# Attention with the division behind the products with V, formed per batch for four heads, and the mask added by a TensorE matmul

### What does this kernel compute?

```python
qkv = qkv.reshape(Bn, Nn, 3, H, HEAD_DIM).transpose(2, 0, 3, 1, 4)
q, k, v = (qkv[0], qkv[1], qkv[2])
mask = jnp.where(adj == 0, -jnp.inf, 0.0)
scores = jnp.einsum('bhid,bhjd->bhij', q, k) / np.sqrt(HEAD_DIM) + mask
attn = jax.nn.softmax(scores, axis=-1)
out = jnp.einsum('bhij,bhjd->bhid', attn, v)
```

### Which lines change?

The mask is the first term of the score accumulation in PSUM, a product of the identity with the mask. VectorE takes a plain maximum of both heads from PSUM, ScalarE's Exp reads PSUM, and the transposes take undivided values. The order of the units is batch, pair of heads, half. The reciprocals of the sums are formed per batch for four heads, spread over the 32 features of each head, transposed on TensorE, and copied to `att_out` by ScalarE; VectorE multiplies the products with V by them. The products with V are formed once per batch, heads in turn. The copies of the transposes are shared: three of eight on ScalarE, five on VectorE.

```diff
-        pr = lambda j: ring[:, j % 4, :]
-        pt = lambda j: ring[:, 4 + j % 4, :]
+        pr = lambda j: ring[:, j, :]
+        pt = lambda j: pts[:, j, :]
...
-        EXP_LAG, NORM_LAG, TURN_LAG, TURN_COPY_LAG, AV_LAG = 1, 2, 4, 4, 6
+        rc_r = lambda b, r: ring[:, 12, (2 * b + r) * P:(2 * b + r + 1) * P]
+        def parts(j):
+            return j // 2 % 2, j // 4, j % 2
+        EXP_LAG, TURN_LAG, RC_LAG, AV_LAG, RC_COPY_LAG, OUT_LAG = 1, 3, 2, 5, 6, 7
+        ACT_TURNS = (1, 4, 6)
...
 # VectorE
-                            ins = dve.tensor_tensor_reduce(pr(j0)[:, h * N:(h + 1) * N], bank[3 + j0 % 2][:, h * N:(h + 1) * N],
-                                                           mbias[:, j0 % 2, h, :], -1.0, -NEG, ALU.add, ALU.min,
-                                                           den[:, j0, h:h + 1])
+                        dve.tensor_reduce(den[:, j0, 0:2], bank[3 + j0 % 2][:, :].rearrange("p (h n) -> p h n", h=2),
+                                          AX_X, ALU.max, negate=True).then_inc(s["mx"], 1)
...
-                            ins = dve.tensor_scalar(pr(j1)[:, h * N:(h + 1) * N], pr(j1)[:, h * N:(h + 1) * N],
-                                                    den[:, j1, 4 + h:5 + h], None, ALU.mult)
+                        for r in range(2):
+                            one = den[:, 4 * b + r:4 * b + r + 3:2, 2:4].rearrange("p x (h o) -> p x h o", o=1)
+                            ins = dve.reciprocal(rc_r(b, r).rearrange("p (x h c) -> p x h c", x=2, h=2),
+                                                 one.to_broadcast([P, 2, 2, DH]))
...
+                    if w and w[2] not in ACT_TURNS:
+                        dve.tensor_copy(pt(j2), bank[5 + j2 % 2][:, :]).then_inc(s["tp_d"], 1)
...
+                        dve.tensor_tensor(o, bank[2][:, b * N:(b + 1) * N], o, ALU.mult).then_inc(s["av_c"], 1)
 # ScalarE
-                            ins = act.activation(pr(j0)[:, h * N:(h + 1) * N], pr(j0)[:, h * N:(h + 1) * N], ACT.Exp,
-                                                 scale=-1.0, bias=den[:, j0, h:h + 1],
-                                                 accum_out=den[:, j0, 2 + h:3 + h])
+                            ins = act.activation(pr(j0)[:, h * N:(h + 1) * N],
+                                                 bank[3 + j0 % 2][:, h * N:(h + 1) * N], ACT.Exp,
+                                                 bias=den[:, j0, h:h + 1], accum_out=den[:, j0, 2 + h:3 + h])
...
+                        act.activation(att_out[:, cols(t3, W)][:, b * N:(b + 1) * N], bank[7][:, b * N:(b + 1) * N],
+                                       ACT.Copy).then_inc(s["rc_c"], 1)
 # TensorE
-                            pe.wait_ge(s["mx"], 8 * t0 + (j0 - 1))
+                            pe.wait_ge(s["ex"], 8 * t0 + (j0 - 1))
                         o = bank[3 + j0 % 2]
+                        mm(o[:, :], identb[:, :], mbias[:, r].rearrange("p a n -> p (a n)"), True, False)
...
-                        pe.wait_ge(s["nrm"], 8 * t2 + (j2 + 1))
+                        pe.wait_ge(s["ex"], 8 * t2 + (j2 + 1))
...
-                        for h in range(2):
-                            c = DH * (2 * hp + h)
-                            for m in range(NB):
-                                ins = mm(bank[7 - 5 * u3][c:c + DH, b * N + r * P:b * N + (r + 1) * P],
-                                         vr(u3)[:, (b * NB + m) * D + c:(b * NB + m) * D + c + DH],
-                                         pt(j3)[:, (h * NB + m) * P:(h * NB + m + 1) * P], m == 0, m == NB - 1)
+                        for r in range(2):
+                            ins = pe.transpose(bank[7][:, b * N + r * P:b * N + (r + 1) * P], rc_r(b, r), ident[:, :])
...
+                        for m in range(NB):
+                            for head in range(HEADS):
+                                hp, h = head // 2, head % 2
+                                x = pts[:, 4 * b + 2 * hp:4 * b + 2 * hp + 2, (h * NB + m) * P:(h * NB + m + 1) * P]
+                                ins = mm(bank[2][head * DH:(head + 1) * DH, b * N:(b + 1) * N]
+                                         .rearrange("c (r n) -> c r n", r=2),
+                                         vr(u3)[:, (b * NB + m) * D + head * DH:(b * NB + m) * D + (head + 1) * DH],
+                                         x, m == 0, m == NB - 1)
```

More of the change, by code:

```diff
@@ L174, in build_program @@
                                        ("hs_lo", [P, 5, 512], F32R))
-        att_out, stk, spl = stage(("att_out", [P, TOK], F32), ("stk", [P, 2, 2, HEADS, 512], F32R),
-                                  ("spl", [P, 2, 4, 512], F32R))
+        att_out, stk, spl, pts = stage(("att_out", [P, TOK], F32), ("stk", [P, 2, 2, HEADS, 512], F32R),
+                                       ("spl", [P, 2, 4, 512], F32R), ("pts", [P, 8, 512], F32))
         vv_hi, vv_lo, e_hi, e_lo = stage(("vv_hi", [P, TOK], F32R), ("vv_lo", [P, TOK], F32R),
@@ L191, in build_program @@
         names += ["xs_a", "q_pe", "k_pe", "v_pe", "q_hi", "k_hi", "q_lo", "k_lo", "v_c", "stk00", "stk01", "stk10", "stk11", "s_done",
-                  "max_on", "mx", "ex", "tp", "tp_c", "av", "rc", "nrm", "av_c"]
+                  "mx", "ex", "tp", "tp_a", "tp_d", "av", "rc", "rc_t", "rc_c", "av_c"]
         names += ["xs_e", "xqv", "xq_c", "xv_c", "xq_l", "xv_l", "z_done", "z_c", "lr", "e_done", "e_c",
@@ L213, in build_program, with turned @@
         xs_r = lambda u: ring[:, 8 + u, :]
-        pr = lambda j: ring[:, j % 4, :]
-        pt = lambda j: ring[:, 4 + j % 4, :]
+        pr = lambda j: ring[:, j, :]
+        pt = lambda j: pts[:, j, :]
         vr = lambda u: ring[:, 10 + u, :]
-        Q_AT, K_AT, V_AT, OUT_AT, V_COPY_AT = 0, 1, 3, 5, 6
-        EXP_LAG, NORM_LAG, TURN_LAG, TURN_COPY_LAG, AV_LAG = 1, 2, 4, 4, 6
+        rc_r = lambda b, r: ring[:, 12, (2 * b + r) * P:(2 * b + r + 1) * P]
+        def parts(j):
+            return j // 2 % 2, j // 4, j % 2
+        Q_AT, K_AT, V_AT, V_COPY_AT = 0, 1, 3, 6
+        EXP_LAG, TURN_LAG, RC_LAG, AV_LAG, RC_COPY_LAG, OUT_LAG = 1, 3, 2, 5, 6, 7
+        ACT_TURNS = (1, 4, 6)
+        def turned(j, by_act):
+            n = sum(i in ACT_TURNS for i in range(j + 1))
+            return n if by_act else j + 1 - n
+        N_ACT = len(ACT_TURNS)
+        N_DVE = 8 - N_ACT
         def unit(t, u, j, lag, total):
@@ L365, in stack @@
                     if h % 2 == 0 and past(t, 2):
-                        sp.wait_ge(s["s_done"], 8 * t + (4 * (h // 2) - 12))
+                        sp.wait_ge(s["s_done"], 8 * t + (2 * (h // 2) - 10))
                     for r, (q, w) in enumerate(((0, 2), (0, 3), (1, 2), (1, 3))):
@@ L686, in attend @@
-                        ins.then_inc(s["mx"], 1)
-                    w = unit(t, u, j, NORM_LAG, T)
-                    if w:
+                        dve.tensor_reduce(den[:, j0, 0:2], bank[3 + j0 % 2][:, :].rearrange("p (h n) -> p h n", h=2),
+                                          AX_X, ALU.max, negate=True).then_inc(s["mx"], 1)
+                    w = unit(t, u, j, RC_LAG, T)
+                    if w and w[2] % 4 == 3:
                         t1, _, j1 = w
+                        b = j1 // 4
@@ L690, in attend @@
                         dve.wait_ge(s["ex"], 8 * t1 + (j1 + 1))
-                        dve.reciprocal(den[:, j1, 4:6], den[:, j1, 2:4]).then_inc(s["rc"], 1)
-                        dve.wait_ge(s["rc"], 8 * t1 + (j1 + 1))
-                        for h in range(2):
-                            ins = dve.tensor_scalar(pr(j1)[:, h * N:(h + 1) * N], pr(j1)[:, h * N:(h + 1) * N],
-                                                    den[:, j1, 4 + h:5 + h], None, ALU.mult)
-                        ins.then_inc(s["nrm"], 1)
@@ L697, in attend @@
[L697 to L701, removed]
+                        if past(t1, 1):
+                            dve.wait_ge(s["rc_t"], 2 * t1 + (b - 1))
+                        for r in range(2):
+                            one = den[:, 4 * b + r:4 * b + r + 3:2, 2:4].rearrange("p x (h o) -> p x h o", o=1)
+                            ins = dve.reciprocal(rc_r(b, r).rearrange("p (x h c) -> p x h c", x=2, h=2),
+                                                 one.to_broadcast([P, 2, 2, DH]))
@@ new lines, in attend @@
+                        ins.then_inc(s["rc"], 1)
+                    w = unit(t, u, j, TURN_LAG, T)
+                    if w and w[2] not in ACT_TURNS:
+                        t2, _, j2 = w
+                        dve.wait_ge(s["tp"], 8 * t2 + (j2 + 1))
+                        if past(t2, 1):
+                            dve.wait_ge(s["av"], 2 * t2 + (j2 // 4 - 1))
+                        dve.tensor_copy(pt(j2), bank[5 + j2 % 2][:, :]).then_inc(s["tp_d"], 1)
+                    w = unit(t, u, j, OUT_LAG, T)
@@ L702, in attend @@
+                    if w and w[2] % 4 == 3:
+                        t3, _, j3 = w
+                        b = j3 // 4
```

(83 more changed lines are left out.)

### Where does the old version spend its time?

The page is one execution under the profiler, slowest core; times in us unless marked ns, Lnnn a source line. Parts: engine busy times, 40 slices in busy tenths (PEclk is TensorE's granted clock), DMA queues, the critical chain, the costliest instruction groups (busy, mean ns, idle before and its releaser), DMA issues.

```text
span 952.0 us, 17738 instructions
## 1 busy us (share of the span) xinstructions
PE 868.2 (91%) x5328; PEld 665.6 (70%) x5328; DVE 715.9 (75%) x1935; ACT 666.4 (70%) x1502; POOL 61.4 (6%) x98
## 2 busy tenths in 40 slices
PE   5998798988999899999967779999999989898996
PEld 4663337887778799987842247777777764898996
DVE  6348795766798887786579769999999986456674
ACT  2557495555988777775546669999999979443486
POOL 1000001110001010000001000000000000112111
PEclk9998999999999999999989979999999999998899
DMA  3260001000000000000000077667667620000022
GB/s 100 77 221 28 0 0 45 1 0 2 22 1 1 23 1 1 1 1 1 1 0 0 10 168 159 141 146 163 139 139 170 138 46 0 1 1 0 23 67 89
DMA packets 42913, 50.60 MB, mean 53 GB/s; under 512 B 6384, under 2 KB 24944, under 8 KB 42352
## 3 DMA queue, kind: packets, MB, share of 16 engines
q1 hardware_dynamic: 41440, 49.57, 21.4%
q10 hardware_dynamic: 1296, 0.42, 0.2%
q0 software_dynamic: 128, 0.00, 0.0%
HBM read 12.21 MB, written 4.19 MB: 17 GB/s over the span
## 4 chain that ended last, share of the span: by engine, by line
PE 70%; DVE 15%; ACT 6%; issue 5%; SPq 1%; DMA 1%; DVEq 0%; ACTq 0%
PE bank L1029 65%; PE bank L1237 5%; DVE ring L608 2%; ACT hl_hi L886 2%; DVE ring L667 1%; ACT y_hi L906 1%; DVE ring L683 1%; DVE hl_lo L653 1%; DVE ring L643 1%; DVE X L570 1%; DVE hl_hi L651 1%; ACT ring L867 1%; DVE ring L631 1%; DVE ring L669 1%; SPq L368 1%
## 5 line engine op out<-in xcount | busy, mean ns | idle before, releaser
L929 ACT ACTIVATE ring<-bank,bl 128x512 f32<-128x512 f32 (+1 forms) x252 | 154.3, 650 | 58.6 <-PE bank L1029 57.9
L947 ACT ACTIVATE ring<-ring,den 128x256 f32<-128x256 f32 x256 | 127.5, 501 | 17.3 <-DVE den L683 17.2
L683 DVE CUSTOM_DVE_ANT_0 ring<-bank,mbias 128x256 f32<-128x256 f32 x256 | 98.0, 420 | 15.8 <-PE bank L1029 10.2
L1029 PE MATMUL bank<-hl_hi,w_hi 128*128 128x512 f32 (+1 forms) x252 | 93.8, 372 | 5.1 <-DVE hl_lo L653 2.8
L1029 PE MATMUL bank<-hl_lo,w_hi 128*128 128x512 f32 (+1 forms) x252 | 93.4, 370 | 0.0
L1029 PE MATMUL bank<-hl_hi,w_lo 128*128 128x512 f32 (+1 forms) x252 | 93.2, 370 | 0.0
L418 POOL COPY ring<-X 128x512 f32 (+1 forms) x64 | 43.5, 680 | 739.3 <-PE bank L1029 407.3
L694 DVE TENSOR_SCALAR ring<-ring,den 128x256 f32<-128x256 f32 x256 | 83.3, 368 | 4.6
L1029 PE MATMUL bank<-ring 128*32 128x128 f32 (+1 forms) x1032 | 83.4, 279 | 0.0
L1029 PE MATMUL bank<-stk 128*128 128x256 f32 x256 | 73.7, 370 | 6.1 <-DMA stk<-spl 5.4
L1237 PE MATMUL bank<-ident,ring 128*128 128x128 f32 x512 | 77.1, 273 | 1.4 <-DVE ring L694 1.4
(11 more groups left out here) (205 smaller groups left out, 2122.2 us busy)
## 6 DMA issues: line engine op xcount, KB each, us to landing
stk<-spl SPq DMA_DIRECT2D x256, 128.0 KB, 2.4
ring<-in_x_tok SPq DMA_DIRECT2D x32, 128.0 KB, 2.2
X<-in_x_feat SPq DMA_DIRECT2D x4, 1024.0 KB, 8.7
out_x<-ring SPq DMA_DIRECT2D x32, 128.0 KB, 1.8
ring<-in_wih_t SPq DMA_DIRECT2D x4, 256.0 KB, 2.7
ring<-in_whh_t SPq DMA_DIRECT2D x4, 256.0 KB, 3.1
adjs<-in_adj SPq DMA_DIRECT2D x1, 256.0 KB, 3.0
adjt<-in_adj_t SPq DMA_DIRECT2D x1, 256.0 KB, 3.3
```

The source lines that it names most:

```text
L683: ins = dve.tensor_tensor_reduce(pr(j0)[:, h * N:(h + 1) * N], bank[3 + j0 % 2][:, h * N:(h + 1) * N], mbias[:, j0 % 2, h, :], -1.0, -NEG, ...
L929: act.activation(ring[:, 2 * gate + u, 0:width], bank[2 * gate + u][:, 0:width], ACT.Tanh if gate == 2 else ACT.Sigmoid, bias=bl[:, p - 1, ...
L947: ins = act.activation(pr(j0)[:, h * N:(h + 1) * N], pr(j0)[:, h * N:(h + 1) * N], ACT.Exp, scale=-1.0, bias=den[:, j0, h:h + 1], accum_ou ...
L1029: return pe.matmul(o, l, r, start=first, stop=last)
```

### How fast was the old version?

| what | before |
|---|---|
| median of 3 runs | 955.26 us (953.37 to 956.58) |
| profiled execution, its time | 953.81 us |
| its span | 952.0 us |
| PE busy | 868.2 us (91%) |
| DVE busy | 715.9 us (75%) |
| ACT busy | 666.4 us (70%) |
| the mask and maximum of attention | first at 554.2 us, last at 775.3 us |

### Faster or slower?

The kernel now needs 3.5% more time.

| what | before | after |
|---|---|---|
| median | 954.32 us (4 runs) | 988.56 us (986.30 to 989.02, 4 runs) |
| ratio | 1 | 1.0353 (95% interval 1.0339 to 1.0367) |
| profiled execution, its time and span | 953.81, 952.0 us | 988.49, 986.7 us |
| one tile of attention, steady | 14.12 us | 16.09 us |

The change makes the kernel 34.2 us slower, all of it in the attention stage: from the first maximum to the last start 255.3 us pass (553.7 to 809.0), against 221.1 us before. Sixteen tiles at 1.97 us more are 31.5 us; the rest lies at the edges of the stage and was not followed.

The account below looks back on a forecast made before the run. The prediction took TensorE to bound the attention stage at 14.12 us a tile. Its terms summed to between +1.4 and -0.5 us a tile; it took +0.6 us, +9 us over sixteen tiles, giving 964 us, range 938 to 984.

Parts of the forecast that it names:

- slack that sets no end: VectorE and ScalarE: four TENSOR_SCALARs of 0.37 us per two units and five of eight 0.58 us copies leave them, shortening nothing.
- The bound was taken to stay with TensorE: Attention stage: TensorE bounds it, with 14.12 us per tile of eight units and 87% of the chain of waits.
- The score bank held until Exp: Score products: each waits for the Exp of two units before, not the maximum, so unevenness costs more; +0.6 us a tile taken.
- its bounds of -0.5 to +1.4: Attention tile: the sum of the TensorE changes from mask, reciprocals' transposes and products with V, in us a tile.
- The products with V: TensorE, issued twice a tile instead of eight times: saves about 0.8 us a tile without overlap, 2.7 us with half overlap.
- the way to the other side: Products with V: four heads overlap fully, about 1 us a batch, tile near 13.2 us, kernel near 940 us.
- overlap by half: Products with V on TensorE: heads in different column strips overlap by half, saving about 2.7 us a tile.
- the prediction's own terms: TensorE, per tile: 14.12 us before, mask product 1.7 us more, reciprocals' four transposes 0.5 us more, less the V saving.
- the columns stay the same, so without overlap only starts are saved: Products with V on TensorE: 4.56 us a tile before; fewer issues without overlap save about 0.8 us a tile.
- The mask's product: TensorE, score accumulation: one added product of 512 columns per unit costs 0.21 us, 1.7 us a tile.

### Why was the prediction wrong?

The prediction was 964 us, range 938 to 984; the kernel took 988.56 us. The direction was right, in the main by luck: 9 us were forecast and 34 us measured, and the main cause was another one.

- **The main cause was not in the sum.** The prediction held that VectorE and ScalarE get slack that sets no end. It took the divisions off VectorE and priced neither the reciprocals nor the five copies of the transposes that VectorE gets for them. Sixteen divisions of 0.37 us a tile went (5.9 us), four reciprocals of 0.92 us and five copies of 0.67 us came (7.0 us). The reciprocals, formed on 128x128 after the spreading, stand in VectorE's order in front of a maximum on which Exp and TensorE wait. With the reciprocals formed on 128x8 sums and the result spread by copies of 0.22 us, the kernel took 963.76 us: 24.8 of the 34.2 us. VectorE's work hardly fell: in one tile of the kernel before it was busy 13.52 of 14.12 us, in one of the changed kernel 13.32 of 16.19. The Trainium skill, VectorE: DVE Perf Modes, section "First, the fixed hardware budget", says that Reciprocal runs as an iterative divide with a repeat count of 8. It states no duration; the trace shows about four times a copy (0.92 us against 0.22 us for one shape).
- **The bound was taken to stay with TensorE.** Before, TensorE was the chain (87% of the stage). The prediction added and subtracted TensorE's own times only. With that engine relieved, the round from scores to maximum to Exp back to the score bank became the limit.
- **The score bank held until Exp: named, and not priced on its own.** The prediction said that scores which wait for Exp rather than the maximum make unevenness cost more, and for that chose +0.6 us a tile out of its bounds of -0.5 to +1.4. A third score bank, with the transposes of the reciprocals moved, took 8.8 us off the changed kernel, and 8.3 us off the one with small reciprocals: 0.5 us a tile. That is the second cause, as far as known; the bank was not tried without the moved transposes.
- **The products with V: inside the bounds, but the bounds led nowhere.** The prediction let them save between 0.8 and 2.7 us a tile; they saved 2.56 us (4.56 before, two batches of 1.00 us now). It also named about 1 us a batch, by full overlap of four heads, as the way to the other side, with a tile of 13.2 us and the kernel at 940 us. That length came, and the kernel did not follow, because TensorE then waited. (The places also disagree: 2.7 us saved already is 0.93 us a batch, and stood in the sum as overlap by half; and with 2.56 us saved the prediction's own terms give 14.12 + 1.7 + 0.5 - 2.56 = 13.76 us a tile.) Nor was it the turn of the heads: run head by head they took 1.02 us. The step "the columns stay the same, so without overlap only starts are saved" left out that these instructions already ran two at a time: before, two started together, and now four do, so 16 instructions of 256 columns took 1.00 us, where 8 of 128 had taken 0.57 us.
- **The mask's product: sized right, and still not what a tile paid.** It was put at 0.21 us a unit on TensorE, 1.7 us a tile. Where TensorE did not wait, a unit took 0.89 us from transposes to transposes with it and 0.68 us without, 0.21 us indeed. With it left out, the tile at the same granted clock was only 0.63 us shorter: TensorE was busy 1.1 us less and stood idle 0.5 us more. A price on TensorE is added to the tile only where TensorE is the bound.

With small reciprocals and a third score bank together the kernel took 955.51 us, 33.1 us less, against 954.78 us for the kernel before beside it: the same within noise. So these two edits take the whole loss back. They do not show that nothing else cost time: the kernel then waits on the copies from `spl` to `stk` (42% of its chain), and what the shorter products with V save is not collected.

### What carries over to other kernels?

When work is taken off the busiest engine, price every new instruction on the engines that were nearly as full, in their order, and walk the round of waits once for the new owner of each buffer. Form a reciprocal on the few values that differ and spread the result by a copy, not the other way round. A relieved TensorE that waits may also lose its clock, so compare kernels only at the same granted clock.

### What did the runs show of the hardware?

- VectorE's reciprocal of 128x128 took 0.92 us, of 128x8 0.19 us; a copy of 128x128 with the same spread 0.22 us.
- Products with 32 stationary columns took 0.063 us an instruction at 256 columns (1.00 us for 16, and 1.02 us head by head) and 0.071 us at 128 (0.57 us for 8). The 256-column ones started four together, 0.22 us from four to four, the 128-column ones two together, 0.11 us from two to two. Why four and not two is open.
- With the mask's 128 products on TensorE left out, its granted clock fell to 1.2 GHz once a tile from 656 us on, there after 3 us in which it was busy 1.31 us, and was back at 2.4 GHz some 3.5 us later; the tile went from 15.46 to 17.07 us and gave the gain back. The Trainium skill, TensorE: Matmul & The Clock Gate, Part 1, says that activity releases the throttle; the trace agrees (granted clock 0.50 from 657 to 659 us with TensorE busy throughout, 1.00 from 660 us on). In the changed kernel, busy 13.49 of 16.19 us in one tile, the clock stayed at 1.00 there.
